# A graph kernel on one core: source rows fetched from the node table, or recomputed from a table of last edges

## The chip, the cores and the metric

One Trainium2 chip, and of it one core. The metric is the device time of one execution in microseconds (us), median of three runs. TensorE is PE, VectorE is DVE, ScalarE is ACT, GpSimd is POOL, SyncE is SP. SP issues most transfers, POOL those with a list of row numbers (an indirect transfer, or call: 125 row numbers each).

## The reference

100,000 nodes with 128 features, 25,000 edges sorted by their target node `dst`, all in fp32. Two layers are added to `x` in turn:

```
h = relu(layernorm(x))
e = elu(batchnorm_edges(concat(h[src], edge_attr) @ W1 + b1))        # per edge
agg = segment_mean(e, dst)                                           # per node, 0 without edges
x = x + elu(batchnorm_nodes(concat(h, agg) @ W2 + b2))
h = relu(layernorm(x))
q, k, v = h @ Wq.T + bq, h @ Wk.T + bk, h @ Wv.T + bv                # 8 heads of 16
s = sum_d(q[dst] * k[src]) / 4;  alpha = segment_softmax(s, dst)
x = x + segment_sum(alpha * v[src], dst) @ Wo.T + bo
```

Most nodes are no edge's target; for those the second layer adds `bo` alone.

## The kernel before

Edges go in 50 chunks of 500 (4 groups `t` of 125 edges, one edge a partition, or feature-major as [128, 500]); nodes in 49 chunks of 2,048. Each stage is a block with a program per engine, and all engines meet at its end. Within one, `pipelined` runs the steps of a chunk shifted by whole iterations, in the order written in its list: entry (4, f) handles chunk n - 4 in iteration n. Semaphores carry every dependence; a buffer has 2 or 4 slots (or 16), and a step waits for the slot's last reader or for its store to land.

- Preparation: run ends, counts and row lists from `dst`: `srci`, `dsti`, and `scai`, which holds `dst` at a run's last edge and a number past the table elsewhere, so that an indirect write drops it.
- First pass: SP loads all of `x`, DVE and ACT take layernorm and keep its two numbers a row (`rstd`, `nmr`), PE sums the Gram matrix of `h`. Beside that an edge loop: POOL gathers `x[src]` (`fetches`), SP loads `edge_attr`, PE projects with W1, and the result stays in `store`, [128, 500] for each chunk (`chunk(c)`).
- Scan (L619 on): elu and a running sum over each run of edges. POOL starts to gather `x[dst]` (`target_rows`), 14 chunks ahead.
- Second edge pass: from the last chunk to the first, the mean goes back over its run; SP writes the gathered rows to `xd_d`; PE projects with W2, and adds what the Gram matrix lacks. The four buffers `pair` hold `h[dst]` and the mean, less one, of a run's last edge (`keep_last`).
- Norms: batchnorm's numbers.
- Node pass: all nodes as if without edges, written to `out`, `bo` included. No POOL.
- H (L1067 on): the new rows of the edges' targets: elu of `store` turned by PE, plus `xd_d`; the last edge of a run is scattered to `out` (`puts`), the rows go to `x1_d`, their queries to `q_d`.
- K: gathers the new rows of `src` from `out` (200 calls), takes off the bias, layernorm into `store`, keys, scores to `s_d`, running maximum to `m_d`.
- I: reads both, exponentials, running sums, division, output projection, plus `x1_d`, scattered to `out` (200 calls).

H must be over before K's gathers, since these read what H scatters. SP's queue runs in program order. An edge tile in DRAM (`edge_rows`) is 125 partitions of 4 rows of 512 bytes; `whole` is 128 partitions of 2,000 bytes. The two helpers of both kinds of POOL calls are at L382 to L394 and L1054 to L1068, and these lines are where the profile puts them:

```
def edge_rows(a, c):
    return a[ds(c * CE, CE), :].rearrange("(t p) f -> p t f", p=TP)     # TP = 125
def whole(a, c):
    return a[ds(c, 1), :, :].rearrange("o p e -> p (o e)")
```

Of the kernel before, what the change touches and what calls it, by code (L numbers as in the profile page):

```python
# [27 lines left out]
T = 16  # L28
# [57 lines left out]
def program(nc, x, src, dst, edge_attr, W1, b1, g1, be1, W2, b2, g2, be2, Wq, bq, Wk, bk, Wv, bv, Wo, bo, out):  # L86
# [5 lines left out]
    s_d = nc.dram_tensor("s_d", (ECH, 128, CE), f32, kind="Internal").ap()  # L92
    m_d = nc.dram_tensor("m_d", (ECH, 128, CE + 1), f32, kind="Internal").ap()
# [4 lines left out]
    with ctx:  # L98
# [30 lines left out]
        scai = sb("scai", [TP, NT], i32)  # L129
        tailc = sb("tailc", [TP, NT])  # L130
# [69 lines left out]
        CO, TA, NTA, INV, TCV, ZE, ON = range(7)  # L200
        row = store[0:1, PAD + 256 * 20:PAD + 256 * 20 + 512]
# [10 lines left out]
        with nc.Block() as block:  # L212
            @block.sync
            def _(sp):
# [19 lines left out]
                sp.wait_ge(rows_st, 80)  # L234

            @block.scalar
            def _(act):
                for w, a in ((w1a, W1[0:D, :]), (w1b, W1[D:2 * D, :]), (w2a, W2[0:D, :]), (w2b, W2[D:2 * D, :]),
                             (wraw[0], Wq), (wraw[1], Wk), (wraw[2], Wv), (wraw[3], Wo)):
                    act.dma_start(w, a).then_inc(load_w, 16)  # L240
# [5 lines left out]
            def _(pool):  # L246
                nc.gpsimd.memset(ident[:, :], 0.0)
# [15 lines left out]
            def _(dve):  # L263
# [16 lines left out]
                nc.vector.memset(zrow[:, :], 0.0)  # L280
                nc.vector.memset(ones_b[:, :], 1.0)
# [77 lines left out]
        b_load, b_attr = ([sem(f"b_{n}{k}") for k in range(4)] for n in ("load", "attr"))  # L359
# [35 lines left out]

        with nc.Block() as block:
            gx, ea = ([tiles(b) for b in buf[q:q + 4]] for q in (0, 4))
            hT, eT = ([b[:, 0:CE] for b in buf[q:q + 2]] for q in (8, 10))
# [3 lines left out]
            def _(sp):  # L402
# [10 lines left out]
                pipelined(sp, NCH, [(0, load), (2, load_attributes, ECH)])  # L413

            @block.vector
            def _(dve):
# [41 lines left out]
                def edge_normalize(c, k):  # L458
                    s = k % 2
                    dve.wait_ge(b_rs, c + 1)  # L460
                    for t in range(TE):
                        last = nc.vector.tensor_scalar(gx[k][:, t, :], gx[k][:, t, :], lnm[s][0:TP, T + t:T + t + 1],
                                                       ln[s][0:TP, RS, T + t:T + t + 1], ALU.subtract, ALU.mult)
                    last.then_inc(b_norm, 1)
# [30 lines left out]
            def _(pool):  # L495
                release(of_preparation)

                def free(c, k):
                    pool.wait_ge(b_tr, nth(c, 4))
                indexed(ECH, *fetches(pool, srci, x, gx, free, b_load))  # L500

            @block.scalar
            def _(act):
# [22 lines left out]
                def evacuate(c, k):  # L526
# [3 lines left out]
                    nc.scalar.activation(hT[s], pT[s][:, 0:CE], ACT.Relu)  # L530
# [11 lines left out]
            def _(pe):  # L542
# [13 lines left out]
                def transpose(c, k):  # L556
# [4 lines left out]
                    for src_t, to in ((gx[k], pT[s]), (ea[k], pA[s])):  # L561
# [4 lines left out]
                def project(c, k):  # L566
# [3 lines left out]
                    nc.tensor.matmul(pU[s][:, 0:CE], w1a[:, :], hT[s], start=True, stop=False)  # L570
# [18 lines left out]
        e_rows = [sem(f"e_rows{k}") for k in range(4)]  # L589
# [32 lines left out]
        with nc.Block() as block:  # L622
# [15 lines left out]
            def _(pool):  # L638
                target_rows(pool, 0, AHEAD)

# [10 lines left out]
            def _(act):  # L651
                act.sem_inc(c_exp, 4)
# [41 lines left out]
        with nc.Block() as block:  # L694
            @block.gpsimd
            def _(pool):
                release(of_scan)
                target_rows(pool, AHEAD, ECH)

            @block.sync  # L700
            def _(sp):
# [9 lines left out]
                pipelined(sp, ECH, [(0, load), (1, keep)])  # L711
# [4 lines left out]
            def _(dve):  # L716
# [43 lines left out]
                def keep_last(c, k):  # L760

                    dve.wait_ge(e_tr, c + 1)
                    nc.vector.scalar_tensor_tensor(pair[k][:, :, 128:256], pA[k % 2][0:TP, :].rearrange("p (t f) -> p t f", t=TE),
# [8 lines left out]
            def _(act):  # L772
                def normalize(c, k):
# [94 lines left out]
        with nc.Block() as block:  # L868
            @block.sync
            def _(sp):  # L870
                for m in range(SLOTS):
                    load_half(sp, m, m)

# [76 lines left out]
        with nc.Block() as block:  # L950
# [46 lines left out]

            @block.scalar
            def _(act):
                def normalize(n, k):  # L1000
# [49 lines left out]
        h_xd, h_keep, h_scat, h_qst = ([sem(f"h_{n}{k}") for k in range(4)] for n in ("xd", "keep", "scat", "qst"))  # L1050
        h_exp, h_z, h_idx, h_cut, h_sums, h_sq, h_var, h_std, h_rs = (
            sem("h_" + n) for n in ("exp", "z", "idx", "cut", "sums", "sq", "var", "std", "rs"))
        h_elu, h_tr, h_x1, h_o, h_norm, h_back, h_ht, h_q, h_put = (
            sem("h_" + n) for n in ("elu", "tr", "x1", "o", "norm", "back", "ht", "q", "put"))  # L1054
# [15 lines left out]
        with nc.Block() as block:  # L1070
            xe, z, hT = ([b[:, 0:CE] for b in buf[q:q + 2]] for q in (0, 2, 4))
            hd = [tiles(b) for b in buf[6:8]]
            qo = [b[:, 0:CE] for b in buf[8:12]]
            xd, x1, ob = ([tiles(b) for b in spare[q:q + 4]] for q in (0, 4, 8))
            pX, pT, pQ = (bank[q:q + 2] for q in (0, 2, 4))

            @block.sync
            def _(sp):
                def load(c, k):
                    sp.wait_ge(h_tr, nth(c, 4))  # L1080
                    sp.dma_start(xd[k], edge_rows(xd_d, c)).then_inc(h_xd[k], 16)

                def keep_rows(c, k):
                    sp.wait_ge(h_o, nth(c))
                    sp.dma_start(edge_rows(x1_d, c), ob[k]).then_inc(h_keep[k], 16)

                def keep_queries(c, k):
                    sp.wait_ge(h_put, nth(c))
# [465 lines left out]
```

## Time and profile before

| | |
|---|---|
| median of 3 runs | 2288.19 us (2287.97 to 2292.19) |
| the profiled execution's own time | 2268.06 us |
| its span, first to last instruction | 2266.3 us |
| PE busy | 1665.5 us, 73% |
| DVE busy | 1819.9 us, 80% |
| ACT busy | 1372.4 us, 61% |
| POOL busy | 1312.7 us, 58%, 1,000 indirect transfers |
| DMA | 373.48 MB, 165 GB/s over the span |
| SP's queue | 308.66 MB, 42.5% of 16 DMA engines |
| PE's granted clock, mean | 0.866 of full speed |

The shares are means over nine stages with different limits, so they are read by stage. "DMA share" is the mean busy share of the core's 16 DMA engines; it does not say how the work is spread over them. "Idle before ... <- X" names what ended an engine's idle time. "issue" is time in which it waited for nothing that the profile shows.

### The profile page before, as it was taken

Reading aid. Unit: us, or ns where it says so; the run is one execution under the profiler, and the core shown is the slowest. Engines: PE = TensorE matmul, PEld = TensorE weight load, DVE = VectorE, ACT = ScalarE, POOL = GpSimd, SP = SyncE. Lnnn points to the kernel's source line nnn. Section 1 sums busy time; section 2 is a strip of 40 time slices with the busy share of each in tenths; the row PEclk is TensorE's granted clock in tenths of the full one; section 3 lists DMA queues with packets and bytes.
Section 4 is the critical chain, followed back from the end, with each engine's and each line's share of the span. In section 5 each row is a group of like instructions: output and inputs, shape, how many; then the busy total and the mean of one; then the engine's idle time right before and its main releaser. Section 6 shows DMA issues by size and latency. Waiting matters only on the chain. (4 is left out here: it accounts for less than half of the span.)

```text
span 2266.3 us, 32585 instructions
## 1 busy us (share of the span) xinstructions
PE 1665.5 (73%) x8368; PEld 1124.9 (50%) x8368; DVE 1819.9 (80%) x5917; ACT 1372.4 (61%) x2963; POOL 1312.7 (58%) x1010
## 2 busy tenths in 40 slices
PE   2888888427999899999985666643665667878872
PEld 2776776104666566666655454531222223766662
DVE  6999998897888599999986666644776777988881
ACT  3999999664666599999975666631222223333330
POOL 3666666587888100000004887878888870888887
PEclk9999999657999999999997889875767777898886
DMA  5766674025554377777753555552455556555541
GB/s 170 223 215 206 217 219 147 24 55 143 151 152 135 106 241 260 259 259 259 257 199 105 162 160 161 159 150 72 138 155 150 151 146 197 165 156 146 154 131 39
DMA packets 296173, 373.48 MB, mean 165 GB/s; under 512 B 73065, under 2 KB 249681, under 8 KB 289717
## 3 DMA queue, kind: packets, MB, share of 16 engines
q1 hardware_dynamic: 213252, 308.66, 42.5%
q0 software_dynamic: 80000, 62.14, 11.3%
q8 instruction: 71, 1.16, 0.2%
q10 hardware_dynamic: 2736, 0.60, 0.1%
q14 instruction: 114, 0.93, 0.1%
HBM read 231.98 MB, written 141.23 MB: 165 GB/s over the span
## 5 line engine op out<-in xcount | busy, mean ns | idle before, releaser
L1065 POOL DMA_INDIRECT out_rows<-xp,scai x200 | 248.5, 1242 | 527.6 <-DVE xp L1185 470.4
L1065 POOL DMA_INDIRECT out_rows<-bufs,scai x200 | 277.5, 1387 | 118.0 <-ACT bufs L1439 59.5
L391 POOL DMA_INDIRECT bufs<-in_x,srci x200 | 242.5, 1212 | 146.6 <-PE bank L563 67.4
L391 POOL DMA_INDIRECT xa<-out_rows,srci x200 | 276.2, 1381 | 66.6 <-issue 55.8
L181 ACT ACTIVATE ln<-ln,epsc 125x4 f32<-125x4 f32 (+1 forms) x202 | 56.8, 293 | 300.6 <-DVE ln L176 300.5
L552 PE MATMUL bank<-hn 128*128 128x129 f32 x1568 | 190.3, 280 | 61.3 <-ACT hn L519 58.6
L1033 PE MATMUL bank<-bufs,w2s 128*128 128x512 f32 x392 | 215.8, 632 | 18.7 <-DVE bufs L989 18.6
L552 PEld LDWEIGHTS bank<-hn 128*128 128x128 f32 x1568 | 181.0, 193 | 72.6 <-ACT hn L519 69.7
L1140 PE MATMUL bank<-ident,bufs 128*125 128x128 f32 x400 | 98.2, 334 | 122.2 <-DMA xa<-xd_d 118.6
L614 POOL DMA_INDIRECT xa<-in_x,dsti x104 | 138.6, 1332 | 54.7 <-issue 31.1
L1323 PE MATMUL bank<-ident,xa 125*128 125x125 f32 x200 | 42.5, 350 | 152.2 <-DVE xa L1289 152.2
L1140 PEld LDWEIGHTS bank<-ident,bufs 128*125 128x125 f32 x400 | 75.7, 235 | 158.5 <-issue 122.2
L1040 PEld LDWEIGHTS bank<-ident,bufs 128*128 128x128 f32 x784 | 97.7, 141 | 104.5 <-issue 101.8
L614 POOL DMA_INDIRECT hn<-in_x,dsti x96 | 127.9, 1332 | 34.2 <-issue 34.2
L989 DVE SCALAR_TENSOR_TENSOR bufs<-bank,bn,bufs 128x512 f32<-128x512 f32 x196 | 145.2, 741 | 0.1
L1016 ACT ACTIVATE bufs<-bank,bn 128x512 f32<-128x512 f32 x196 | 137.1, 699 | 1.1 <-PE bank L1033 1.0
L1439 ACT COPY bufs<-bank 125x512 f32<-125x512 f32 x50 | 29.2, 584 | 170.0 <-DMA out_rows<-bufs,scai 162.2
L516 ACT ACTIVATE hn<-xa,nmr,rstd 128x128 f32<-128x128 f32 x325 | 127.7, 480 | 6.7 <-DVE nmr L434 6.1
L516 ACT ACTIVATE hn<-xp,nmr,rstd 128x128 f32<-128x128 f32 x312 | 122.6, 480 | 4.6 <-DVE nmr L434 4.2
L1270 DVE TENSOR_TENSOR xa<-xa,bob 125x512 f32<-125x512 f32 x50 | 34.6, 693 | 110.8 <-DMA xa<-out_rows,srci 110.8
L1026 PE MATMUL bank<-ident,hn 128*128 128x128 f32 x784 | 118.9, 275 | 4.1 <-ACT hn L1004 2.2
L1011 ACT ACTIVATE bufs<-bank 128x512 f32<-128x512 f32 x196 | 119.0, 607 | 1.8 <-PE bank L1026 1.8
(250 smaller groups left out, 5050.7 us busy)
## 6 DMA issues: line engine op xcount, KB each, us to landing
xa<-in_x SPq DMA_DIRECT2D x25, 1024.0 KB
xa<-in_x SPq DMA_DIRECT2D x50, 512.0 KB, 4.4
xp<-in_x SPq DMA_DIRECT2D x24, 1024.0 KB
xp<-in_x SPq DMA_DIRECT2D x48, 512.0 KB, 4.5
out_rows<-xa SPq DMA_DIRECT2D x48, 512.0 KB, 2.9
out_rows<-xp SPq DMA_DIRECT2D x48, 512.0 KB, 2.9
m_d<-hn SPq DMA_DIRECT2D x50, 250.5 KB, 3.2
hn<-m_d SPq DMA_DIRECT2D x50, 250.5 KB, 3.2
```

The costliest lines, as they stand in the source:

```text
L391: nc.gpsimd.indirect_dma_start(dest[k][:, t, :], None, table[:, :], bass.IndirectOffsetOnAxis(ap=index[:, col:col + 1], axis=0)).then_inc( ...
L516: nc.scalar.activation(hn[s][:, j, 0:128], xin[k][:, j, :], ACT.Relu, scale=rstd[:, ds(c * T + j, 1)], bias=nmr[:, ds(c * T + j, 1)])
L552: last = nc.tensor.matmul(gram_h, hn[s][:, j, 0:128], hn[s][:, j, 0:129], start=False, stop=last_chunk and j == T - 1)
L614: nc.gpsimd.indirect_dma_start(gx[c % RING][:, t, :], None, x[:, :], bass.IndirectOffsetOnAxis(ap=dsti[:, col:col + 1], axis=0)).then_inc( ...
L989: nc.vector.scalar_tensor_tensor(wv[n % 4][:, :], pY[n % 3][:, :], bn[:, T2O:T2O + 1], xe[n % 4][:, :], ALU.add, ALU.max).then_inc(g_elu, 1)
L1011: nc.scalar.activation(hT[n % 4][:, :], pT[n % 2][:, :], ACT.Relu).then_inc(g_ht, 1)
L1016: nc.scalar.activation(xe[n % 4][:, :], pY[n % 3][:, :], ACT.Exp, bias=bn[:, T2:T2 + 1]).then_inc(g_exp, 1)
L1026: last = nc.tensor.transpose(pT[n % 2][:, t * 128:(t + 1) * 128], hn[n // 4 % 2][:, 4 * (n % 4) + t, 0:128], ident[:, :])
L1033: nc.tensor.matmul(pY[n % 3][:, :], w2s[:, :], hT[n % 4][:, :], start=True, stop=True).then_inc(g_y, 1)
L1040: last = nc.tensor.transpose(pO[n % 3][:, t * 128:(t + 1) * 128], wv[n % 4][:, t * 128:(t + 1) * 128], ident[:, :])
L1065: nc.gpsimd.indirect_dma_start(out[:, :], bass.IndirectOffsetOnAxis(ap=scai[:, col:col + 1], axis=0), rows[k][:, t, :], None, bounds_check ...
L1140: nc.tensor.matmul(into, z[s][:, t * TP:(t + 1) * TP], ident[:, :], start=True, stop=False)
```

## The change

Loop K no longer fetches the sources' new rows from `out`. A source's new row needs its old row, the mean of its incoming edges, and W2; so these are kept and the row is computed anew for each edge. A table `last_d` (one number a node) gets, for each target node, the number of its last edge, by 200 indirect writes of four bytes a row (`id_put`), after a fill with the number E, which means none; 200 indirect reads at `src` (`id_get`) bring it back as `lasti`. The first pass stores the gathered source rows (`xs_d`) and their layernormed, transposed form (`hs_d`); the second edge pass stores its means (`agg_d`, with a row of zeros at E). A new loop H gathers `agg_d` at `lasti`, projects, and does for source and target both what H did for the target; it leaves the sources' features in `store`. A new loop I does K's keys, scores and maximum and I's rest in one, with no `s_d` and no `m_d`; `bo` less one, which H's scatter supplied with the row, is added by a product with `ones`. H's scatter is gone. ACT's function tables are loaded by hand, once a stage, and H's square root is exp(-0.5 ln).

The 100 units of table work (4 transfers each) are dealt to the stages by five numbers: 2 units in the scan, 6 in the second edge pass, 3 in the norms, 68 in the node pass, 21 ahead of the first gather of H, none in the first pass. Line numbers shift by some 10 to 100.

```diff
+    xs_d = nc.dram_tensor("xs_d", (E, D), f32, kind="Internal").ap()
+    hs_d = nc.dram_tensor("hs_d", (ECH, 128, CE), f32, kind="Internal").ap()
+    agg_d = nc.dram_tensor("agg_d", (E + 1, D), f32, kind="Internal").ap()
+    last_d = nc.dram_tensor("last_d", (N, 1), i32, kind="Internal").ap()
...
+                sp.dma_start(last_d.rearrange("(p n) o -> p (n o)", p=TP), none).then_inc(rows_st, 16)
+                sp.dma_start(agg_d[E:E + 1, :], zrow[0:1, 0:128]).then_inc(rows_st, 16)
...
+        UNITS = 2 * ECH
+        M_FIRST, M_SCAN, M_TARGET, M_NORM, M_NODES = 0, 2, 8, 11, 79
...
+        def map_units(pool, first, last):
+            for u in range(first, last):
+                if u == ECH:
+                    for t in range(TE):
+                        pool.wait_ge(id_put[t], 16 * ECH)
+                for t in range(TE):
+                    col = u % ECH * TE + t
+                    if u < ECH:
+                        nc.gpsimd.indirect_dma_start(last_d[:, :], bass.IndirectOffsetOnAxis(ap=scai[:, col:col + 1], axis=0),
+                                                     edgei[:, col:col + 1], None, bounds_check=N - 1, oob_is_err=False
+                                                     ).then_inc(id_put[t], 16)
+                    else:
+                        nc.gpsimd.indirect_dma_start(lasti[:, col:col + 1], None, last_d[:, :],
+                                                     bass.IndirectOffsetOnAxis(ap=srci[:, col:col + 1], axis=0)
+                                                     ).then_inc(id_get[t], 16)
```

The first pass, SP:

```diff
+                def keep_rows(c, k):
+                    sp.wait_ge(b_load[k], loaded(c, k, TE))
+                    sp.dma_start(edge_rows(xs_d, c), gx[k]).then_inc(b_xs[k], 16)
+                def keep_features(c, k):
+                    sp.wait_ge(b_ht, nth(c))
+                    sp.dma_start(whole(hs_d, c), hT[k]).then_inc(b_hs[k], 16)
+                pipelined(sp, NCH, [(0, load), (2, load_attributes, ECH), (4, keep_rows, ECH), (8, keep_features, ECH)])
```

The first pass, POOL: what a gather's slot waits for:

```diff
-                    pool.wait_ge(b_tr, nth(c, 4))
+                    pool.wait_ge(b_norm, nth(c, 4))
+                    if c >= 4:
+                        pool.wait_ge(b_xs[k], 16 * (c // 4))
```

POOL's table work in the scan, the second edge pass, the norms and the node pass:

```diff
+                map_units(pool, M_FIRST, M_SCAN)
+                map_units(pool, M_SCAN, M_TARGET)
+                map_units(pool, M_TARGET, M_NORM)
+                map_units(pool, M_NORM, M_NODES)
```

The second edge pass, SP:

```diff
+                def keep_mean(c, k):
+                    sp.wait_ge(e_agg, c + 1)
+                    sp.dma_start(edge_rows(agg_d, there(c)), pair[k][:, :, 128:256]).then_inc(e_ast[k], 16)
+                pipelined(sp, ECH, [(0, load), (1, keep), (7, keep_mean)])
```

H, POOL:

```diff
+                map_units(pool, M_NODES, UNITS)
+                for t in range(TE):
+                    pool.wait_ge(id_get[t], 16 * ECH)
+                for c in range(ECH):
+                    after(pool, h_atr, c, HF)
...
+                        nc.gpsimd.indirect_dma_start(ag[c % HF][:, t, :], None, agg_d[:, :],
+                                                     bass.IndirectOffsetOnAxis(ap=lasti[:, col:col + 1], axis=0)
```

H, SP, with HX = 6 and HF = 4:

```diff
+                def load_features(c, k):
+                    after(sp, h_y, c, HF)
+                    sp.dma_start(hs[c % HF], whole(hs_d, c)).then_inc(h_hs[c % HF], 16)
+                def load_rows(c, k):
+                    after(sp, h_ns, c, HX)
+                    sp.dma_start(xs[c % HX], edge_rows(xs_d, c)).then_inc(h_xs[c % HX], 16)
+                    after(sp, h_nd, c, HX)
+                    if c >= HX:
+                        sp.wait_ge(h_keep[c % HX], 16 * (c // HX))
+                    sp.dma_start(xd[c % HX], edge_rows(xd_d, c)).then_inc(h_xd[c % HX], 16)
...
+                pipelined(sp, ECH, [(0, load_features), (3, load_rows), (8, keep_rows), (12, keep_queries)])
```

H, the order of ACT's and DVE's steps:

```diff
+                pipelined(act, ECH, [(2, elu_source), (2, elu_target), (5, logs), (8, evacuate), (6, normalize_source),
+                                     (5, roots), (0, mean), (9, put)])
+                pipelined(dve, ECH, [(6, negate), (4, add_rows), (3, elu), (4, stats), (6, normalize_target), (4, add_halves),
+                                     (4, square), (4, variance)])
```

I, what DVE takes over (the product, the maximum, the cap) and the order of its steps:

```diff
+                    nc.vector.scalar_tensor_tensor(kq[c % 2], pK[:, 0:CE], cols[:, BK:BK + 1], qs[k],
+                                                   ALU.add, ALU.mult).then_inc(i_kq, 1)
...
+                    nc.vector.tensor_copy(mx[k][:, 0:1], mx[(k - 1) % 4][:, CE:CE + 1])
+                    nc.vector.tensor_tensor_scan(mx[k][:, 1:CE + 1], nb[c % 2], pS[c % 2][:, 0:CE],
+                                                 mx[(k - 1) % 4][:, CE:CE + 1], ALU.add, ALU.max).then_inc(i_max, 1)
...
+                    nc.vector.tensor_tensor(dd[k], dd[k], nb[c % 2], ALU.min).then_inc(i_cap, 1)
...
+                pipelined(dve, ECH, [(1, times), (4, guard), (2, maximum), (6, attend), (4, invert), (2, differences),
+                                     (3, weigh), (2, cap), (3, accumulate)])
```

SP's queue in the first pass, some chunks in: one iteration before, then one of the change (`xa` is a node tile, 1 MB).

```order
L412 DMA bufs<-in_edge_attr 125x4x128
L210 DMA xa<-in_x 128x2048
L412 DMA bufs<-in_edge_attr 125x4x128
L210 DMA xp<-in_x 128x2048
L412 DMA bufs<-in_edge_attr 125x4x128
```

```order
L448 DMA bufs<-in_edge_attr 125x4x128
L452 DMA xs_d<-bufs 125x4x128
L456 DMA hs_d<-bufs 128x500
L216 DMA xa<-in_x 128x2048
L448 DMA bufs<-in_edge_attr 125x4x128
```

Each iteration now also issues the store of the gathered rows and that of the features.

SP's queue in H, in its middle: before, and then the change (`x_d<-xp` is the store to `x1_d`; the tiles' names are those of the buffers that lie there).

```order
L1085 DMA x_d<-xp 125x4x128
L1089 DMA q_d<-bufs 128x500
L1081 DMA xa<-xd_d 125x4x128
L1085 DMA x_d<-xp 125x4x128
L1089 DMA q_d<-bufs 128x500
```

```order
L1181 DMA hn<-hs_d 128x500
L1185 DMA xa<-xs_d 125x4x128
L1189 DMA xp<-xd_d 125x4x128
L1193 DMA x_d<-xp 125x4x128
L1197 DMA q_d<-bufs 128x500
```

A chunk has three tiles of 125 partitions where it had two, and two of 128 partitions where it had one.

POOL from the node pass on, in the changed program (before, it had no call in the norms and the node pass, then 200 to `out_rows` in H, 200 from it in K, 200 to it in I).

```order
L423 DMA last_d<-edgei,scai 100000x1 x12
L936 UNCONDITIONAL_BRANCH
L1070 UNCONDITIONAL_BRANCH
L423 DMA last_d<-edgei,scai 100000x1 x156
L427 DMA lasti<-last_d,srci 125x1 x116
L1022 UNCONDITIONAL_BRANCH
L1163 UNCONDITIONAL_BRANCH
L112 ISA x2
L427 DMA lasti<-last_d,srci 125x1 x84
L1173 DMA xa<-agg_d,lasti 125x128 x200
```

The norms have 12 calls, the node pass 272, and H has 84 reads ahead of its first gather.

## Rows read from the trace of the kernel before

**Rows 1.** Stretches: us, busy time by engine (instructions), PE's granted clock, DMA share, GB/s

```profile
30.00:412.00 382.00, 317.79 (x2170) 257.92 (x2170) 366.49 (x1842) 359.83 (x890) 242.49 (x200) 1.00 0.64 197
412.00:519.00 107.00, 28.15 (x50) 5.02 (x50) 94.19 (x118) 67.72 (x90) 83.63 (x56) 0.51 0.18 45
519.00:769.00 250.00, 243.01 (x1054) 158.78 (x1054) 200.86 (x754) 145.21 (x351) 182.81 (x144) 0.97 0.51 137
...
776.00:1184.00 408.00, 383.02 (x1960) 243.22 (x1960) 399.89 (x882) 400.32 (x883) 0.00 (x0) 0.99 0.71 246
1184.00:1528.00 344.00, 204.18 (x1100) 161.42 (x1100) 211.27 (x900) 193.30 (x297) 248.46 (x200) 0.82 0.51 148
1528.00:1894.00 366.00, 209.96 (x450) 80.87 (x450) 247.66 (x901) 95.95 (x251) 276.17 (x200) 0.71 0.48 141
1894.00:2266.00 372.00, 272.55 (x1550) 212.18 (x1550) 284.98 (x452) 109.82 (x201) 277.48 (x200) 0.82 0.48 135
```

**Rows 2.** The same view: the start of H, and the node pass's first loads

```profile
1202.00:1212.00 10.00, 5.96 (x28) 5.99 (x29) 3.90 (x12) 2.92 (x5) 0.00 (x0) 0.50 0.33 98
770.00:776.00 6.00, 2.70 (x16) 2.23 (x16) 2.45 (x14) 0.29 (x1) 0.00 (x0) 0.66 0.94 298
```

**Rows 3.** H's edge tiles by line: ns min/median/max of the issue, and who waited

```profile
L1081 SPq DMA_DIRECT2D xa<-xd_d x50: 252/364/2901, 1201.3 to 1485.6; - x50
...
  PE bank L1140: 118.6, 43
...
L1085 SPq DMA_DIRECT2D x_d<-xp x50: 252/2606/3376, 1213.0 to 1504.1; - x50
```

**Rows 4.** DMA queues (packets, MB, share of 16 engines) and issues (us to landing)

```profile
q0 software_dynamic: 80000, 62.14, 11.3%
...
xa<-in_x,dsti POOLq DMA_INDIRECT x104, 4.5
```

**Rows 5.** Timeline of SP: first issues of the second edge pass, of the norms, of H

```profile
519.18 1.01 SPq L710 DMA_DIRECT2D xd_d<-xa  x2
...
769.04 1.29 SPq L866 DMA_DIRECT2D xa<-in_x  x3
...
1201.27 3.85 SPq L1081 DMA_DIRECT2D xa<-xd_d  x3
```

**Rows 6.** Timeline of POOL: around the scan's end, and the second edge pass's last call

```profile
514.08 1.21 POOL L614 DMA_INDIRECT hn<-in_x,dsti  x1 [0.30 <-issue]
520.57 1.21 POOL L614 DMA_INDIRECT hn<-in_x,dsti  x1 [5.28 <-issue]
...
745.78 1.21 POOL L614 DMA_INDIRECT xa<-in_x,dsti  x1 [0.30 <-issue]
```

**Rows 7.** Groups by line: out<-in, shapes, count | busy us, mean ns | idle before

```profile
L983 DVE TENSOR_SCALAR bufs<-bufs,cols 128x512 f32<-128x512 f32 x196 | 94.0, 479 | 7.6 <-ACT bufs L1016 7.6
...
L1289 DVE TENSOR_SCALAR xa<-xa,lnm,ln 125x128 f32<-125x128 f32 x200 | 57.3, 387 | 0.0
...
L975 DVE TENSOR_SCALAR hn<-xa,rstd,nmr 128x128 f32<-128x128 f32 x150 | 46.3, 338 | 0.5 <-PEq L868 0.5
...
L975 DVE TENSOR_SCALAR hn<-xp,rstd,nmr 128x128 f32<-128x128 f32 x144 | 44.7, 339 | 0.0
...
L442 DVE TENSOR_SCALAR hn<-xa,rstd,nmr 128x128 f32<-128x128 f32 x75 | 23.7, 445 | 0.0
```

**Rows 8.** The same view: work that the new loops take over

```profile
L516 ACT ACTIVATE hn<-xa,nmr,rstd 128x128 f32<-128x128 f32 x325 | 127.7, 480 | 6.7 <-DVE nmr L434 6.1
...
L1307 DVE TENSOR_TENSOR_SCAN hn<-bufs,hn 128x500 f32<-128x500 f32 x50 | 62.6, 1252 | 0.6 <-DVE hn L1307 0.6
...
L656 ACT ACTIVATE bufs<-store,bn 128x500 f32<-128x500 f32 x50 | 40.0, 802 | 24.0 <-DVE store L684 24.0
...
L1299 DVE SCALAR_TENSOR_TENSOR bufs<-bank,cols,xa 128x500 f32<-128x500 f32 x50 | 36.4, 728 | 0.2 <-PE bank L1334 0.2
```

**Rows 9.** I by line: the last product on DVE, ns min/median/max, first and last start

```profile
L1528 DVE TENSOR_TENSOR xp<-xa,bank x50: 603/614/676, 1914.8 to 2224.0; 128x500 f32<-128x500 f32 x50
```

More of the change, by code:

```diff
@@ L588, in program @@
         RING, AHEAD = 16, 14
-        e_rows = [sem(f"e_rows{k}") for k in range(4)]
+        e_rows, e_ast = ([sem(f"e_{n}{k}") for k in range(4)] for n in ("rows", "ast"))
         e_load, e_xd = ([sem(f"e_{n}{k}") for k in range(RING)] for n in ("load", "xd"))
@@ new lines, in program @@
+        i_q, i_x1, i_cont, i_scat = ([sem(f"i_{n}{k}") for k in range(4)] for n in ("q", "x1", "cont", "scat"))
+        i_k, i_kq, i_s, i_mark, i_nb, i_max, i_edge, i_diff, i_cap, i_exp = (
+            sem("i_" + n) for n in ("k", "kq", "s", "mark", "nb", "max", "edge", "diff", "cap", "exp"))
+        i_v, i_w, i_sum, i_ones, i_den, i_rec, i_wide, i_rep, i_attn, i_o, i_out, i_first = (
+            sem("i_" + n) for n in ("v", "w", "sum", "ones", "den", "rec", "wide", "rep", "attn", "o", "out", "first"))
@@ L1090, in _, with load_rows @@
-                pipelined(sp, ECH, [(0, load), (4, keep_rows), (10, keep_queries)])
-                for k in range(4):
-                    sp.wait_ge(h_keep[k], 16 * in_slot(k))
-                    sp.wait_ge(h_qst[k], 16 * in_slot(k))
+                    after(sp, i_kq, c, 4)
+                    sp.dma_start(qs[k], whole(q_d, c)).then_inc(i_q[k], 16)
+                    after(sp, i_mark, c, 4)
+                    mark_load(sp, c, cont[k], i_cont[k])
+                def load_rows(c, k):
+                    after(sp, i_o, c, 4)
+                    sp.dma_start(x1[k], edge_rows(x1_d, c)).then_inc(i_x1[k], 16)
@@ L1095, in _, with starts @@
+                pipelined(sp, ECH, [(0, load), (6, load_rows)])
             @block.scalar
             def _(act):
-                for q in (h_x1, h_ht, h_put):
-                    act.sem_inc(q, 4)
+                def starts(c, k):
+                    after(act, i_mark, c)
+                    after(act, i_cap, c, 2)
+                    nc.scalar.activation(nb[c % 2], pC[:, 0:CE], ACT.Identity, scale=BIG, bias=epsc[:, 3:4]).then_inc(i_nb, 1)
                 def exp(c, k):
-                    act.wait_ge(h_elu, nth(c, 2))
-                    nc.scalar.activation(xe[k % 2], chunk(c), ACT.Exp, scale=bn[:, S2:S2 + 1], bias=bn[:, T2:T2 + 1]).then_inc(h_exp, 1)
@@ L1157, in _, with keys, scores @@
-                pipelined(pe, ECH, [(1, transpose), (6, back), (8, project)])
+                def keys(c, k):
+                    after(pe, i_kq, c, 1)
+                    nc.tensor.matmul(pK[:, 0:CE], wkT[:, :], chunk(c), start=True, stop=True).then_inc(i_k, 1)
+                def scores(c, k):
+                    after(pe, i_kq, c)
+                    after(pe, i_diff, c, 2)
+                    nc.tensor.matmul(pS[c % 2][:, 0:CE], blk[:, :], kq[c % 2], start=True, stop=True).then_inc(i_s, 1)
@@ new lines, in marks, with values, denominators @@
+                def marks(c, k):
+                    pe.wait_ge(i_cont[k], loaded(c, k))
+                    after(pe, i_nb, c, 1)
+                    nc.tensor.matmul(pC[:, 0:CE], ones_b[0:1, :], cont[k], start=True, stop=True).then_inc(i_mark, 1)
+                def values(c, k):
+                    after(pe, i_w, c, 1)
+                    nc.tensor.matmul(pV[:, 0:CE], wvT[:, :], chunk(c), start=True, stop=True).then_inc(i_v, 1)
+                def denominators(c, k):
+                    after(pe, i_sum, c)
+                    after(pe, i_den, c, 1)
+                    for t in range(TE):
+                        last = nc.tensor.matmul(lanes[:, t, :], ll[c % 2][:, t * TP:(t + 1) * TP], pick, start=True, stop=True)
+                    last.then_inc(i_ones, 1)
@@ L1485, in _ @@
+                nc.vector.memset(mx[3], 0.0)
                 nc.vector.memset(ll[1], 0.0)
```

633 lines of the change are left out of this document (273 added, 360 removed).

## The prediction

> **What bounds the kernel now.** I read the stretches first [rows 1], then what holds each. There are nine: preparation to 30 us, first pass to 412, scan to 519, second edge pass to 769, a short stage of norms to 776, node pass to 1184, then three edge loops that I call H (to 1528), K (to 1894) and I. The reader is to see that in the first pass and the node pass DVE and ACT are busy throughout (366 and 360 of 382 us, 400 and 400 of 408), that PE fills the second edge pass (243 of 250), and that in H, K and I no engine is above 77%. All DMA shares are at most 0.71, which looks harmless. It is a mean over 16 DMA engines, though, and the next view shows why a mean misleads. In the first 10 us of H only five loads of `xd_d` are in flight. The share is 0.33, that is 0.33 x 16 = 5.3 engines' worth, at 98 GB/s; with the node tiles in flight it is 0.94 and 298 GB/s [rows 2]. So a tile of 125 partitions x 4 rows (256,000 bytes; an edge tile below) runs on about a third of the engines and takes 256,000 / 98 GB/s = 2.61 us. In H there are two such tiles a chunk. There SP's issue of the `x1_d` store lasts 2.6 us in the median, against 0.25 at the least, and PE waits 118.6 us for `xd_d` loads [rows 3]: if every tile could go to free engines, two of them in 6.5 us would hold up nobody. I read it as one narrow path, always the same engines.
>
> The Trainium skill has a rule for this (DMA: Bandwidth & Descriptors, the part on how many engines a DMA runs on): SP's transfers use the largest number up to 16 that divides the slowest dimension of both sides, and the lowest-numbered engines. By that rule 125 partitions give 5 engines, always the same. The share in the burst agrees; which engines they are no row here shows. This rule speaks against the change, which adds 150 edge tiles. By the rule the sum stays as below; without it 2309 us, the first rival.
>
> **Prices on the narrow path.** Each is time on each of those engines. An edge tile: 2.61 us. An indirect call: the software queue took 11.3% of 2266 us for 1,000 calls [rows 4], so 0.26 us. A node tile of 1.05 MB in the first pass: the node pass moves 246 GB/s at share 0.71 [rows 1], so 346 GB/s and 3.03 us. A full tile of 128 partitions x 2,000 bytes, from K: 0.48 x 366 = 176 us, less 51 for 200 gathers, over 150 tiles, is 0.83 us. Check on H: 100 x 2.61 + 50 x 0.83 + 200 x 0.26 = 354 us, and H really lasted 327 (from 1201.3 [rows 5]). So H already is at this bound, and the prices are dear by 8%; I multiply by 0.92.
>
> **The change, stage by stage.**
> Preparation: one 400 KB fill of the table, 4 us at 98 GB/s and half covered by PE's transposes: +2 (0 to 4). The iota and the memset run while DVE waits for weights: nothing.
>
> First pass: before, 45 x 3.03 + 50 x 2.61 + 200 x 0.26 = 318 of 382 us. Added are 50 stores to `xs_d` (130 us) and 50 to `hs_d` (41): 490, x 0.92 = 451. The way of a last chunk through a loop adds some 25 (the second edge pass ended 22 us after its last gather was issued, 745.8 to 769.0 [rows 5, 6]). I take 478, +96; the ends are +60 (prices dear here by 15%) and +135 (full prices, plus gaps where the gather waits for its store in the queue). Were DMA free, cover would be complete: the gather's new wait has two iterations of 7.6 us in hand.
>
> Scan: POOL's last of 56 calls ends at 515.3 and the next stage begins at 519.2 [rows 5, 6]: POOL ends this stage, and 3.9 us pass behind it. Eight more calls at the pace of its last four (1.21 + 0.30 = 1.51 us) give +12 (at the stage's mean, 83.6 / 56 + 0.30 = 1.79, it would be +14).
>
> Second edge pass: before 50 x 2.61 + 50 x 0.83 + 144 x 0.26 = 209 of 250. Fifty stores of `agg_d` make it 339, x 0.92 + 22 = 334 to 336: +86 (+18 to +115). POOL's 24 further calls (36 us) would end at 783 + 3.9; they lie beneath the stores and cost nothing. Without that cover they are the +18.
>
> Norms: 7 us today (769 to 776 [rows 1]). POOL starts 1.4 us late, as before the second edge pass [rows 5, 6], issues 12 calls, 18.1, then 3.9: 23.4, +16.
>
> Node pass: POOL, idle today, gets 272 calls, 411 us, and waits once some 4.5 us for landings [rows 4]: 416, beside DVE's 400. What it costs is on DVE, which is full. `tensor_scalar` from and to SBUF takes 339 ns here while POOL is idle; the same operation in the first pass, POOL calling, 445; in K it is 387 [rows 7]. The node pass has 294 of these and 196 longer ones: 490 x 0.048 = 24 us by K, 490 x 0.106 = 52 by the first pass, and 60 since calls come 15% denser here. I take +45, towards the first pass, which shares the shape. POOL's own call I leave at 1.21, as in the first pass (242 us for 200 [rows 1]).
>
> Here too a rule is to be weighed. The row says that DVE is stretched and POOL is not. The Trainium skill (SBUF — State Buffer, on the shared port pair) says that DVE in its two-port mode locks GpSimd out for the whole instruction, and whoever starts first has the pair. By the row the sum has +45; by the rule POOL may lose too, and the time is the third rival's 2665.
>
> H and K become one loop. POOL first issues the 84 reads left over: 1.4 + 84 x 1.51 + 4.5 until they land, then 6.0 for the first four gathers and 4.5 until those land: 143 us in which ACT and PE stand behind the first mean, and SP, whose fifth feature load waits for the first projection, has fetched little. Then per chunk three edge tiles, two full ones, four gathers: 7.83 + 1.66 + 1.02 = 10.5, x 50 x 0.92 = 486. No engine reaches this pitch of 9.7: ACT has some 7.8 (four of 0.48, two of 0.80 [rows 8], seven of about 0.6 and two small ones), DVE some 7, POOL 6.2. With 25 for the tail: 654. Before, H and K took 1894 - 1201.3 = 693: -39 (-75 to 0). What is saved is real: a scatter and a gather of 200 calls each, and H to K's 20 us of waiting for them.
>
> Loop I: DVE had 285 us, 5.70 a chunk [rows 1]. It gets the product (0.73) and the maximum scan (1.25) [rows 8]; the cap replaces the old minimum at the same price; the copy is about 0.1. 7.8, and the guard now waits for denominators that start when DVE's last scan ends, with one 0.73 us product as cover: some 0.4 more, 8.2. x 50 = 410, and 40 at the ends (before: 372 less 50 x 6.3 [rows 9], 57, partly queued scatters). 450, +78 (+40 to +125: without the wait, or with PE the bound, I's 5.5 us a chunk and most of K's 4.2, if it is granted no more than their 0.82 and 0.71).
>
> **Sum:** 2 + 96 + 12 + 86 + 16 + 45 - 39 + 78 = +296 us on the span of 2266 (own time 2268): 2562. The plain runs had a median of 2288, so 2584; I say 2585.
>
> **Rivals.**
> *Edge tiles spread over free engines.* For: all mean shares leave room. Against: rows 2 and 3. Then first pass +5, second edge pass +18, the new H at ACT's pitch, 7.8 less some overlap: 143 + 50 x 7.4 + 25 = 538, -155, the rest as above: +21, 2309. Chance 0.09.
> *Faster.* The same, and one mechanism more, the new H running at the engines' pure work: with the other terms at +176, the kernel breaks even where a chunk of H takes 7.0 us (143 + 350 + 25 = 518). At 6.8, the stretch at its low end and I without its wait (+40): -72, 2216. For: the 400 calls and half the loop ends are gone. Against: H was at its DMA bound with two edge tiles a chunk and now has three. Chance 0.04.
> *POOL locked out in the node pass.* If each call waits for one `tensor_scalar` of 0.48: 272 x 1.99 = 541, and POOL ends the stage some 80 us later than I have it: 2665. For: DVE spends 185 of 408 us in such operations [rows 7]. Against: the first pass. Chance 0.12.
> *The table does not save what it says.* Should a four-byte transfer cost a call more than a row's, the 84 + 272 + 12 exposed calls pay it: 0.3 us each is +110. It lies inside my range.
>
> **Numbers.** The forecast has 0.75, the rivals 0.09, 0.04 and 0.12. The forecast's own spread, its terms' ends taken as independent, is about 70 us; with the locked-out case the range is 2450 to 2730, and leaves out the first two rivals. A measurement of this kernel can tell about 0.2% (5 us) from no change; only values near the first rival could fall there. Faster 0.05, same 0.02, slower 0.93.
>
> **What would show it.** Right: the first pass near 480 us with DVE below 0.8 busy and waiting for loads; SP issues of `xs_d`, `agg_d`, `x1_d` with medians over 2 us; the second edge pass near 335; some 143 us from H's start to PE's first transpose, then chunks of 9.7; chunks of 8.2 in I; the node pass's 339 ns at 400 or more. Wrong: a first pass under 400 would refute the narrow path and with it two thirds of the loss; POOL calls over 1.7 us in the node pass would be the third rival.

## The result, and the profile of the changed kernel

The changed kernel has a median of 2583.28 us (2561.71 to 2590.78, 4 runs), the kernel before 2288.84 beside it: 1.127 times as long (95% interval 1.120 to 1.134). Ratios go by the runs in the faster of two states that executions fall into, so they can differ a little from the quotient of two medians. The forecast was 2585 us, in a range of 2450 to 2730. The changed kernel's profiled execution took 2590.78 us, span 2589.0. The view of stretches, columns as in [rows 1], bounds at SP's first issues and without the scan: first pass, second edge pass, norms, node pass, the new H in two parts (before and from PE's first transpose), the new I.

```profile
34.80:513.30 478.50, 363.21 (x2170) 301.78 (x2170) 364.15 (x1847) 359.27 (x891) 242.67 (x200) 0.89 0.67 208
...
629.70:972.80 343.10, 266.80 (x1054) 170.81 (x1054) 198.56 (x754) 149.93 (x351) 206.33 (x168) 0.91 0.53 137
972.80:994.20 21.40, 4.03 (x16) 3.63 (x16) 3.42 (x19) 0.29 (x1) 14.28 (x12) 0.50 0.71 197
994.20:1446.80 452.60, 388.99 (x1960) 243.12 (x1960) 410.89 (x882) 402.15 (x883) 344.49 (x272) 0.97 0.84 220
1446.80:1586.00 139.20, 0.06 (x1) 0.06 (x1) 0.00 (x0) 0.00 (x0) 108.37 (x90) 0.50 0.12 14
1586.00:2117.30 531.30, 313.50 (x1300) 204.69 (x1301) 293.48 (x1150) 331.63 (x700) 242.02 (x195) 0.83 0.61 142
2117.30:2589.00 471.70, 428.29 (x1850) 264.53 (x1850) 380.89 (x603) 139.97 (x250) 268.88 (x200) 0.85 0.30 80
```

The reader is to see that DVE does the same 364 us of work in the first pass, now in 478.5 us, at a DMA share of only 0.67; and that POOL alone works in the 139.2 us at H's start.

The lines view of the new stores and loads on SP (ns min/median/max of the issue, first and last start), in the order `xs_d`, `agg_d` (one of its two buffers), `x1_d`:

```profile
L452 SPq DMA_DIRECT2D xs_d<-bufs x50: 327/3806/5079, 49.0 to 497.4; - x50
...
L772 SPq DMA_DIRECT2D agg_d<-gram x26: 2192/2658/4363, 650.4 to 964.9; - x26
...
L1193 SPq DMA_DIRECT2D x_d<-xp x50: 327/3271/5786, 1630.7 to 2102.9; - x50
```

All three medians are over 2 us, as SP's issue of `x1_d` was before [rows 3]. In the first pass POOL's gathers waited 51.9 us for `xs_d` stores. The view of waits in the new H (engine and line, what it waited for: us, times, longest):

```profile
DVE ln L1330 <- ACT ln L1230: 183.9, 45, 13.5
...
ACT bufs L1256 <- DMA q_d<-bufs: 152.7, 41, 17.8
```

The lines view once more: one step that gives the pace of H (DVE's elu of the source), one that gives that of I (DVE's second scan), and what the guard of I waited for:

```profile
L1306 DVE SCALAR_TENSOR_TENSOR bufs<-bufs x50: 665/670/681, 1599.3 to 2092.3; 128x500 f32<-128x500 f32 x50
...
L1510 DVE TENSOR_TENSOR_SCAN xa<-hn,xa,xp x50: 1226/1235/1265, 2136.2 to 2548.2; 128x500 f32<-128x500 f32 x50
...
  PE bank L1439: 48.0, 50
```

First to last start over 49 gives 10.06 us a chunk in H and 8.41 in I.

### The profile page after: what moved, and what is told of

It is laid out like the page before. It is cut to its first block and busy times, and to the rows that moved or that the text cites. A ratio compares the mean times of both kernels' runs of the same rounds, so it can differ in the third digit from the quotient of the medians.

```text
span 2589.0 us, 32283 instructions
## 1 busy us (share of the span) xinstructions
PE 1797.1 (69%) x8418; PEld 1196.8 (46%) x8418; DVE 1756.3 (68%) x5418; ACT 1451.9 (56%) x3165; POOL 1522.1 (59%) x1211
## 5 line engine op out<-in xcount | busy, mean ns | idle before, releaser
L1147 POOL DMA_INDIRECT out_rows<-bufs,scai x200 | 268.9, 1344 | 272.4 <-ACT bufs L1411 218.4
L1173 POOL DMA_INDIRECT xa<-agg_d,lasti x200 | 248.8, 1244 | 218.6 <-PE bank L1266 166.9
L423 POOL DMA_INDIRECT last_d<-edgei,scai x200 | 244.6, 1223 | 152.8 <-issue 149.2
L607 PE MATMUL bank<-hn 128*128 128x129 f32 x1568 | 234.5, 320 | 105.1 <-ACT hn L572 104.0
L427 POOL DMA_INDIRECT lasti<-last_d,srci x200 | 254.2, 1271 | 75.0 <-issue 67.1
L607 PEld LDWEIGHTS bank<-hn 128*128 128x128 f32 x1568 | 225.6, 233 | 115.7 <-ACT hn L572 114.4
L1298 PE MATMUL bank<-bufs,wqT 128*128 128x500 f32 x100 | 70.3, 792 | 147.3 <-ACT bufs L1256 147.3
L1306 DVE SCALAR_TENSOR_TENSOR bufs<-bufs 128x500 f32<-128x500 f32 x50 | 33.5, 671 | 171.9 <-ACT bufs L1218 171.9
L1250 ACT COPY bufs<-bank 128x500 f32<-128x500 f32 x50 | 28.4, 567 | 188.3 <-PE bank L1266 188.3
L1330 DVE SCALAR_TENSOR_TENSOR ln<-lnm,ln 125x8 f32<-125x8 f32 x50 | 8.4, 167 | 183.9 <-ACT ln L1230 183.9
```

The costliest lines, as they stand in the source:

```text
L423: nc.gpsimd.indirect_dma_start(last_d[:, :], bass.IndirectOffsetOnAxis(ap=scai[:, col:col + 1], axis=0), edgei[:, col:col + 1], None, boun ...
L427: nc.gpsimd.indirect_dma_start(lasti[:, col:col + 1], None, last_d[:, :], bass.IndirectOffsetOnAxis(ap=srci[:, col:col + 1], axis=0)).then ...
L607: last = nc.tensor.matmul(gram_h, hn[s][:, j, 0:128], hn[s][:, j, 0:129], start=False, stop=last_chunk and j == T - 1)
L1147: nc.gpsimd.indirect_dma_start(out[:, :], bass.IndirectOffsetOnAxis(ap=scai[:, col:col + 1], axis=0), rows[k][:, t, :], None, bounds_check ...
L1173: nc.gpsimd.indirect_dma_start(ag[c % HF][:, t, :], None, agg_d[:, :], bass.IndirectOffsetOnAxis(ap=lasti[:, col:col + 1], axis=0)).then_i ...
```

## The experiments

Eight kernels ran: E1 to E4, with the kernel before at a median of 2284.56 us beside them, then E5 to E8, with it at 2280.85. Stages are separate blocks, so an edit in one is read in that stage. All stages in us, from the profiled executions, between SP's first issues (norms and node pass together):

| | prep. | first pass | scan | 2nd edge | norms + node | H | K | I | span |
|---|---|---|---|---|---|---|---|---|---|
| before | 30.4 | 383.7 | 105.1 | 249.9 | 432.2 | 327.0 | 365.3 | 372.7 | 2266.3 |
| changed | 34.8 | 478.5 | 116.4 | 343.4 | 473.7 | 670.5 | - | 471.7 | 2589.0 |
| E1 | 35.5 | 379.8 | 116.4 | 268.7 | 467.6 | 569.0 | - | 470.3 | 2307.4 |
| E2 | 35.6 | 418.7 | 116.4 | 266.4 | 469.2 | 637.2 | - | 448.9 | 2392.5 |
| E3 | 35.2 | 474.4 | 116.5 | 341.3 | 444.7 | 1080.7 | - | 428.4 | 2921.2 |
| E4 | 30.4 | 383.7 | 105.0 | 250.3 | 432.1 | 329.4 | 366.2 | 369.9 | 2267.0 |
| E5 | 34.8 | 398.8 | 105.1 | 255.4 | 450.6 | 471.3 | - | 424.7 | 2140.7 |
| E6 | 37.5 | 398.3 | 105.2 | 255.0 | 449.8 | 461.1 | - | 419.6 | 2126.4 |
| E7 | 34.7 | 843.8 | 116.4 | 678.9 | 463.1 | 1199.6 | - | 468.8 | 3805.3 |
| E8 | 31.0 | 378.6 | 105.0 | 249.9 | 432.3 | 325.5 | 362.2 | 377.1 | 2261.5 |

### E1: the same bytes on more engines

```diff
+        def edge_move(sp, to, rows, sema):
+            for a, b in ((0, 112), (112, TP)):
+                sp.dma_start(to[a:b, :, :], rows[a:b, :, :]).then_inc(sema, 16)
...
-                    sp.dma_start(edge_rows(xs_d, c), gx[k]).then_inc(b_xs[k], 16)
+                    edge_move(sp, edge_rows(xs_d, c), gx[k], b_xs[k])
```

and so for the other seven; the waits count 32 instead of 16.

> The changed kernel with every tile of 125 partitions moved by two transfers, 112 partitions and 13, same bytes, same places. Theory (narrow path: such a tile runs on about a third of the 16 engines, always the same): a split tile costs 2.61 x 5.3 / 16 = 0.87 us of all engines. The first pass falls from 478 to 380-400 us (45 x 3.03 + 100 x 0.87 + 42 + 52 = 317 of DMA, so DVE and ACT bound it again), the second edge pass from 343 to 265-280 (POOL's 24 further calls end it), the new H from 10.06 us a chunk to 7.2-7.8 (ACT's work), so 670 to 535-555; I keeps its 472. Total 2300, 2260 to 2350. Rival, the loss is the bytes, not the number of engines: all stages within 2% of the changed kernel, 2580. Rival, SP's issues bound the stages: slower, as there are 250 more: over 2600.

Measured: 2302.18 us, 1.0065 times the kernel before (1.0041 to 1.0088), so 281 us less than the changed kernel. The stretches of its first pass and of H from PE's first transpose:

```profile
35.50:415.30 379.80, 318.91 (x2170) 258.98 (x2170) 362.70 (x1847) 358.47 (x890) 242.19 (x200) 0.99 0.93 262
...
1407.30:1837.10 429.80, 288.64 (x1300) 178.88 (x1301) 292.54 (x1150) 331.92 (x700) 244.10 (x195) 0.90 0.86 176
```

The first pass is back to 380 us at a DMA share of 0.93 and 262 GB/s, where the same bytes ran at 0.67 and 208. SP's issues are twice as many and each shorter (`xs_d` 0.63 us in the median for 3.81). Both rivals fall. The total is also near the 2309 of the prediction's first rival, which had such tiles on free engines. Only H is longer than expected, 569 for 535 to 555, at 8.0 us a chunk: DVE waits 102 us for the inverse roots from ACT, and ACT still 50 for `q_d` stores.

### E2: only the added tiles split; E3: no table work in the node pass

E2 also leaves out I's product of `ones` and `bom` (its output lacks `bo` less one in the rows of the edges' targets). E3 also moves a step of DVE in I:

```diff
-        M_FIRST, M_SCAN, M_TARGET, M_NORM, M_NODES = 0, 2, 8, 11, 79
+        M_FIRST, M_SCAN, M_TARGET, M_NORM, M_NODES = 0, 2, 8, 11, 11
...
-                pipelined(dve, ECH, [(1, times), (4, guard), (2, maximum), (6, attend), (4, invert), (2, differences),
+                pipelined(dve, ECH, [(1, times), (2, maximum), (4, guard), (6, attend), (4, invert), (2, differences),
```

> The changed kernel, only the tiles of 125 partitions that the change added are split in 112 and 13 (the stores of xs_d and agg_d, the load of xs_d). Loop I leaves out the product with ones that adds bo less one, so that part of the result is missing. Narrow path: first pass 45 x 3.03 + 50 x 2.61 + 50 x 0.87 + 42 + 52 = 403, x 0.92 + 25 = 395; second edge pass 265-280; H 2 x 2.61 + 0.87 + 1.66 + 1.02 = 8.8 a chunk, x 0.96 as measured for the changed kernel = 8.4, so 588 us. Rival, bytes: 478, 343, 670. Loop I, theory that PE is its bound (428 of 472 us busy): the pitch falls from 8.41 to 7.6-7.8 and the guard's 48 us of waiting shrink to under 20. Rival, the guard waits for the latency of the denominators: the pitch stays 8.3-8.5, since the removed product stands behind them.

Measured (2394.22 us in one run): the dose matters as the narrow path says, though each step is smaller than priced. H goes 10.06, 9.41, 8.00 us a chunk with one and then three tiles split, 637 us for 588 expected; the first pass 478.5, 418.7 (395 expected), 379.8. The second edge pass, 266.4, is as expected. The removed 2.61 less 0.87 should have given 87 us in the first pass, and gave 60. I's pitch fell to 8.03 and the guard's wait from 48.0 to 29.7 us: between both expectations.

> The changed kernel with no table work in the node pass: its 68 units move to the lead of H. In loop I DVE's guard is moved behind the maximum. Node pass, theory that POOL's calls stretch DVE: 425 +- 4 us as before the change, and its tensor_scalar of 128 x 128 back from 399/394 ns to 339-345. Rival, the table's transfers crowd the loads: the stage comes back, the 399 ns stay or move by under 20. H's lead grows from 139 to 272 x 1.51 + 139 = 550 us. Loop I, theory that PE is its bound: the pitch stays 8.3-8.45 and the wait moves to another step of DVE; rival, latency of the denominators: the guard's wait goes below 5 us and the pitch is 7.6-7.8. Total 2583 - 27 + 411 = 2967 by the first, 2930 by the rival.

Measured (2922.96 us in one run): PE's first transpose in H came at 550.3 us, and the stage grew by 410.2 us for 272 calls, 1.51 us each, as expected. The pitch of I is 7.56, and of the guard's wait 3.3 us are left. The rival holds: the latency of scan, denominators and guard bound I, not PE's sum of work, though PE is busy 401 of 428 us. The node pass came back to 424.3 us. But the durations did what neither expectation had. Node pass, groups by line of DVE, in the changed kernel and then in E3:

```profile
L1047 DVE TENSOR_SCALAR hn<-xa,rstd,nmr 128x128 f32<-128x128 f32 x150 | 51.8, 399 | 21.1 <-PEq L936 13.6 <-DMA xa<-in_x 7.2
L1047 DVE TENSOR_SCALAR hn<-xp,rstd,nmr 128x128 f32<-128x128 f32 x144 | 50.6, 394 | 8.0 <-DMA xp<-in_x 8.0
```

```profile
L1047 DVE TENSOR_SCALAR hn<-xa,rstd,nmr 128x128 f32<-128x128 f32 x150 | 56.0, 436 | 12.9 <-PEq L936 12.9
L1047 DVE TENSOR_SCALAR hn<-xp,rstd,nmr 128x128 f32<-128x128 f32 x144 | 54.4, 439 | 0.0
```

And E3's node pass as a stretch:

```profile
987.80:1412.10 424.30, 382.74 (x1960) 243.21 (x1960) 399.85 (x882) 400.06 (x883) 0.00 (x0) 0.97 0.68 233
```

Without a single POOL call the mean is 436 ns, longer than the 399 beside 272 calls, while DVE's busy time is 399.85 us, the 399.89 of the kernel before. DVE's records overlap: the sum over E3's groups is 545 us, over those of before 464, both in 400 us of busy time. So the mean of a group cannot be read as contention here; the busy time of the stretch can. Read in that way POOL's calls cost DVE 11 us (410.89 less 399.89), and 15 us more go to waits for node rows from DRAM (7.2 and 8.0, absent in E3). 11 + 15 is the stage's +27 but for one.

### E4 and E8: the kernel before, split, and with eight slots

E4 is E1's edit on the kernel before. E8 adds eight buffers, in place of four, for the rows that H scatters and stores.

> The kernel before, with all its tiles of 125 partitions split in 112 and 13 (the loads of edge_attr, xd_d twice and x1_d, the stores of xd_d and x1_d). Narrow path: H, at its transfers' bound before, falls from 327 (6.5 a chunk) to 270-300, where POOL's calls (4 x 1.5 = 6.0 with gaps) are next; first pass 375-382 and second edge pass 245-250, which DVE and PE hold; I 366-372. Total 2289 - 40 = 2249, 2225 to 2275. Rival, bytes: 2289 within 0.5%, H's issue of the x1_d store still 2.6 us.

> The kernel before with its tiles split in 112 and 13, and in H eight slots for the rows that are scattered and stored, instead of four; its loads of x1_d, xd_d and edge_attr as in the split version. Splitting alone left H at 329 us (327), with 92 us of DVE waiting for the scatters to land. Theory, the slots' return holds H: with eight the waits go and H ends with POOL's calls, 200 x 1.51 + 13 at the start = 315, 308 to 320. Rival, POOL's calls alone hold it already: 325 to 329. Total 2265 - 12 = 2253, 2240 to 2270.

Measured: E4 2264.74 us, 0.9905 of the kernel before (0.9887 to 0.9923); E8 2265.54, 0.9965 (0.9929 to 1.0001) where the kernel before beside it ran from 2251 to 2291. In E4's profiled execution no stage is shorter by more than 3 us. That of the kernel before, however, was 20 us faster than its plain median, so the table cannot show where the plain runs gained their 1%; its cause stays open. What counts is H: 327.0 before, 329.4 split, 325.5 with eight slots too. Its waits in E4, columns engine and line, waited for, us, times, longest:

```profile
PE bank L1144 <- DVE bufs L1177: 98.5, 43, 4.6
DVE xp L1189 <- DMA out_rows<-xp,scai: 91.9, 44, 3.8
POOL out_rows L1069 <- issue: 58.5, 192, 0.3
...
PE bank L1144 <- DMA xa<-xd_d: 20.9, 1, 20.9
```

SP's issue of `x1_d` fell from 2.6 to 0.38 us in the median, and PE's 118.6 us of waiting for `xd_d` [rows 3] are gone, but for 20.9 at the start. PE waits for DVE instead, in the same time. So the narrow path was there, but the 270 to 300 us expected without it did not come. Eight slots cut DVE's 92 us of waiting for scatters to 65 and win 4 us: H takes what E8's rival, POOL's calls alone, gives. By the trace POOL is the limit, with 252 us of calls and 58 between them in 329; no run took calls away from it, so this is argued and not shown. The second edge pass of before did not move either, nor did the first pass in E4 (378.6 us in E8): PE, DVE and ACT fill them.

### E5 and E6: the table's work dealt anew

```diff
+        M_FIRST, M_SCAN, M_TARGET, M_NORM, M_NODES = 12, 12, 16, 16, 84
...
+                    if c - 1 in range(4 * M_FIRST):
+                        map_units(pool, (c - 1) // 4, (c - 1) // 4 + 1, [(c - 1) % 4])
...
-                map_units(pool, M_NODES, UNITS)
...
+                    j = c - (M_NODES - ECH)
+                    if j >= 0:
+                        pool.wait_ge(h_got, 64 * (j + 1))
...
+                    if issued < late and c * late >= issued * (ECH - 4):
+                        pool.wait_ge(h_got, 64 * issued)
+                        map_units(pool, M_NODES + issued, M_NODES + issued + 1, got=h_got)
+                        issued += 1
```

> The changed kernel with the tiles split in 112 and 13, the guard behind the maximum, and the table's 100 units dealt anew: 12 in the first pass (one transfer behind each chunk's gather), none in the scan, 4 in the second edge pass, none in the norms, 68 in the node pass, and the last 16 between the gathers of H, each landed before the gather that needs it. Theory: POOL's exposed calls in the scan, the second edge pass, the norms and H's lead are what stands there, so against the split kernel's stages: first pass 380 to 395 (POOL 248 calls x 1.51 = 375 becomes as long as DVE), scan 116 to 105, second edge pass 269 to 250, norms and node pass 468 to 454, H 569 to 430-460 (POOL 264 x 1.51 = 399, and the ends), I 470 to 428 as measured with the guard moved. Total 2302 + 5 - 11 - 19 - 14 - 125 - 42 = 2096, 2060 to 2150. Rival: H's calls for the table delay the gathers and the pitch of 8.0 stretches to 10 or more: H 520 or more, total over 2160.

Measured: 2138.98 us, 0.941 of the kernel before (0.932 to 0.949). H as a stretch, from SP's first issue on, and the line of PE's first transposes:

```profile
1244.70:1716.00 471.30, 302.29 (x1300) 187.12 (x1300) 296.72 (x1150) 333.22 (x700) 324.47 (x264) 0.86 0.78 165
```

```profile
L1280 PE MATMUL bank<-ident,xa x200: 267/270/471, 1255.2 to 1670.5; 125*128 125x125 f32 x100
```

PE's first transpose comes 10.5 us into the stage, not 139, and the pitch is 8.51 us (8.00 in E1): 128 us won ahead, 26 given back in the loop. H's 471 are above the 430 to 460 expected, and below the rival's 520. The rival's mechanism is in it all the same: PE waits for the gathers 29 times in H, 123 us with the start. The first pass is 19 us longer than in E1 for 48 calls: POOL, 302 us busy and the gaps between calls, now goes as long as DVE, and the DMA share is 0.98; which of them sets the stage no run separates.

E6 adds four slots for the queries, and the product with `ones` in bf16:

```diff
-                    nc.tensor.matmul(pO[0:TP, :].rearrange("p (t f) -> p t f", t=TE), ones[0:1, 0:TP],
-                                     bom[0:1, :].unsqueeze(1).to_broadcast([1, TE, 128]), start=True, stop=False)
+                    nc.tensor.matmul(pO[0:TP, :].rearrange("p (t f) -> p t f", t=TE), ones3[:, 0:TP],
+                                     bom3.unsqueeze(1).to_broadcast([3, TE, 128]), start=True, stop=False)
```

> As the run before it, and two edits: H's queries have four slots instead of two, and in loop I the product with ones takes bo less one as three bf16 rows that add up to the fp32 value, 0.42 us by the marks' product of that form in place of 2 x 0.58. H: ACT's waits for the q_d store (50 us in the split kernel) go; POOL's calls hold the stage all the same, so 0 to -15 us. Loop I: if PE is what stands behind the guard's move (400 of 428 us busy), 428 becomes 395-412; rival, DVE (377 us) and the chain through it hold it: 422-430. Total 2096 - 25, 2040 to 2095 by the first, within 0.5% of the run before by the rival.

Measured: 2128.43 us, 0.937 (0.929 to 0.944), the fastest of all. H takes 10 us less, inside the 0 to 15 expected: ACT's waits for `q_d`, 10.3 us in E5, are gone. I takes 5 us less. Its 419.6 lie under the rival's 422 to 430 and above the theory's 395 to 412, nearer the rival: PE drops from 393 to 367 busy us and the stage hardly follows. The total missed the theory's 2040 to 2095, since E5 already had.

### E7: cut at 64

```diff
-            for a, b in ((0, 112), (112, TP)):
+            for a, b in ((0, 64), (64, TP)):
```

> The changed kernel with each tile of 125 partitions moved as 64 and 61. The Trainium skill (DMA: Bandwidth & Descriptors, the part on how many engines a DMA runs on) has the largest number up to 16 that divides the slowest dimension, so 64 go to 16 engines and 61, a prime, to one. Worked out from the rows, one engine moves 98 GB/s / 5.3 = 18.5 GB/s, so 61 x 2,048 bytes take 6.75 us on that engine, and the 64 0.43. First pass (136 + 100 x 7.2 + 42 + 52) x 0.95 = 900 us, second edge pass 750-800, H 3 x 7.2 + 2.7 = 24.3 a chunk, 1340, I 9.1 a chunk, 480-510; total some 4000 (3500 to 4300). Rival, a tile runs on few engines because of its size or its 125 rows, or the engines are spread: as the kernel split in 112 and 13, 2300, or as the changed kernel, 2583.

Measured: 3806.98 us in one run. Its first pass:

```profile
34.70:878.50 843.80, 471.73 (x2170) 386.67 (x2170) 363.30 (x1847) 364.27 (x890) 241.99 (x200) 0.72 0.40 118
```

The same bytes and the same number of transfers as in E1, cut at 64 and not at 112, take 844 us for 380, at share 0.40. The stages come out at 85 to 98% of what was worked out from one engine for 61 partitions (844 of 900, 679 of 750 to 800, 1200 of 1340, 469 of 480). Loop I, with one such tile a chunk, did not move from the changed kernel's 472 us at all, so it tests nothing. The cleanest number is H's pace, by the same step of DVE as before:

```profile
L1310 DVE SCALAR_TENSOR_TENSOR bufs<-bufs x50: 667/668/691, 2288.8 to 3281.5; 128x500 f32<-128x500 f32 x50
```

That is 20.26 us a chunk, and three transfers of 61 partitions at the expected 6.75 us each are 20.25: they go one behind the other on one engine's rate. The Trainium skill's rule (DMA: Bandwidth & Descriptors, "Why a DMA increments its semaphore by 16 and not by 1") gives 5 engines for 125 partitions, and 16 and 1 for 64 and 61. The share in the burst (5.3 engines) and this pace agree with it. No run names the engines; that the three tiles of a chunk do not overlap says that they use the same one.

## Why the prediction came out

**Right in its main step.** The narrow path was to cost 96 us in the first pass and 86 in the second edge pass; measured were +94.8 and +93.5, and E1 takes 99 and 75 of them back by splitting the tiles alone. Scan +11.3 (forecast +12), norms +14.0 (+16), and H's lead of 139 us (143) are POOL's calls at 1.51 us each; with those calls moved elsewhere E5 has the scan back at 105.1, the norms and node pass 17 us under E1 and the lead at 10.5. A call with four-byte elements costs what one with rows does: H's lead with its 84 calls came out 4 us under its forecast.

**The total agrees better than the terms do.** The terms gave +296 on the span; the spans differ by 322.7. The 20 us that I added for the kernel before's plain runs were right for it, but the changed kernel's profiled execution lies 7 us above its median, not 20 below. Two deviations cancel in 2585; the spans were missed by 27.

**Mis-sized: the node pass,** +45 for +27.4, and the reason with it. Four executions with these same calls (the changed kernel, E1, E2, E7) took 463 to 474 us for norms and node pass, so the figure itself moves by 10. My term was 490 operations by the stretch of their mean durations [rows 7]. E3 shows that these means move by 100 ns with no calls at all. The step that failed is reading a mean of overlapping records as a price. The sign that I had named, 400 ns in place of 339, did come (399 and 394), and by E3 it proves nothing: that was luck. The third rival, POOL locked out, is refuted: 344.49 us for 272 calls, 1.27 each, and the stage ended 27 us later, not 125. A call took 1.20 us in H's lead and 1.19 in the norms, where DVE is idle, so beside DVE it lost at most 0.08 here. By the Trainium skill's rule (SBUF — State Buffer, on the shared port pair) POOL may lose time to DVE; in this stage hardly any was lost. In loop I the calls took 1.34 us in the changed kernel and 1.45 in E3; no run shows why.

**Mis-sized: loop I,** +78 for +99. The pitch was 8.41 for 8.2, and beside 50 of these the ends were 51 us for 40. I gave the guard's wait 0.4 us a chunk; it was 0.96. With one product less on PE (E2) 0.59 was left. I read this as the plain way from DVE's scan over the four products to the guard, and the other 0.36 as PE not being free when the scan ended. One more DVE step ahead of the guard (E3) removed nearly all of it.

**Half right: the new H,** -39 for -21.8, at 10.06 us a chunk for 9.7. The bound was the narrow path, as E1 and E2 show. The step that failed is the calibration: "H already is at this bound", from 354 us worked out and 327 measured. In E4 the tiles are split and H stays 329, so another limit stood just as near, by the trace POOL's calls, and 327 did not measure the path. The factor 0.92 was near by luck: the changed H took 10.06 us of 10.51 at full price, 0.96. (The 486 in the sum is 483 by its own factors; that changes nothing.) Preparation was +4.4 for +2.

## What to carry to other kernels

- A mean DMA share of 0.6 to 0.7 does not mean room. Where tiles have a partition count like 125, take one burst with only such tiles in flight, and compare its share. Then try another cut of the same bytes: the first pass took 478 us with 125 partitions, 380 with 112 and 13, and 844 with 64 and 61. The cut into 112 and 13 was worth 281 us of 2583.
- Work moved to an idle engine is free only while that engine does not end a stage. What stood in the scan, the norms and H's lead was work that, placed between the calls of other stages (E5), cost 19 us in the first pass and 26 in H.
- A wait that vanishes need not give time: the 118.6 us of waiting in H before went, and H stayed as long. To say which one binds, remove one and look at the stage, not at the waits.

## What the runs showed of the hardware that I had not expected

- DVE's recorded durations depend on something other than the work: 741, 748, 846 and 854 ns in the mean for the same operation (the elu's second half in the node pass) in the kernel before, the changed one, E3 and E4, with DVE busy 400, 411, 400 and 400 us. What makes the records overlap more in some executions stays open.
- Splitting the added tiles alone gave 60 us in the first pass, where the prices gave 87. Whether 112 and 13 partitions run at less than 16 engines' rate, or DVE, busy 366 of the 419 us, took the rest, was not tried.
- PE's granted clock was lower where the same 2,170 products were spread over more time: 0.99 in E1's first pass (380 us), 0.89 in the changed kernel's (478), 0.72 in E7's (844). PE's busy time for them was 319, 363 and 472 us.
